# Attention probabilities of half of the keys packed two to a word before the transposing DMA, and unpacked on GpSimd

### What is the reference?

```python
q = _fq_sym(q, axis=-1); k = _fq_sym(k, axis=-1); v = _fq_sym(v, axis=2)
attn = jnp.einsum('bhqd,bhkd->bhqk', q, k)
attn = jax.nn.softmax(attn.astype(jnp.float32), axis=-1)
attn = _fq_unsigned(attn, axis=-1)      # s = max/255; clip(round(attn / s), 0, 255) * s
out = jnp.einsum('bhqk,bhkd->bhqd', attn, v)
...
x = x + jnp.tanh(g_xattn[0]) * (out @ Wp + bp)
x = x + jnp.tanh(g_ffn[0]) * _L0_ffn_ref(_layernorm(x, axis=-1), ...)   # top 4 of 32 experts + a shared one
```

### What was edited?

The first 1024 keys stay as they were (8 chunks of f16 words). The probabilities of the last 1024 keys are written as plain bytes, two neighbouring keys to a 16-bit word, so that they fill 4 chunks; the DMA turns 12 chunks. In a turned packed chunk each word holds an even key's byte and an odd key's byte. GpSimd copies them into a new tile `pU` as bf16, even and odd keys apart, with two copies for each unit, and TensorE multiplies these; the order of v's rows is changed to fit, and the corrections by 1024 are needed for the first half alone (4 for each unit). The turned tile has 5 buffers instead of 4, the heads are 7 units behind instead of 6, and the unpacking 6. The setup fills half as much of `words` and makes half of the sums of v.

```diff
-        v_corr = sb("v_corr", [P, NT // 2, D], F16)
+        v_corr = sb("v_corr", [P, NT // 4 + 1, D], F16)
...
-        NB, NW, MR = 4, 3, 8
-        words = sb("words", [P, NW, T], U16)
-        pT = sb("pT", [P, NB, NT, P], F16)
+        NB, NW, NU, MR = 5, 3, 3, 8
+        WIDE, PACKED = NT // 2, NT // 4
+        CHUNKS = WIDE + PACKED
+        words = sb("words", [P, NW, CHUNKS * P], U16)
+        pT = sb("pT", [P, NB, CHUNKS, P], F16)
+        pU = sb("pU", [P, NU, PACKED, 2, P], BF16)
...
-        LAG_X, LAG_V = 3, 6
+        LAG_X, LAG_U, LAG_V = 3, 6, 7
...
+        def keys_of(kt):
+
+            if kt < NT // 2:
+                return slice(kt * P, (kt + 1) * P)
+            c, two = divmod(kt - NT // 2, 2)
+            start = T // 2 + 2 * c * P + two
+            return slice(start, start + 2 * P - 1, 2)
...
-        def tensor_heads(u, half):
+        def tensor_heads_wide(u):
             t, h = divmod(u, H)
             cols = slice(h * HD, (h + 1) * HD)
             pe.wait_ge(p_turned[u % NB], 16 * (u // NB + 1))
             pe.wait_ge(heads_out_ok, t)
-            for kt in range(half * NT // 2, (half + 1) * NT // 2):
-                ins = nc.tensor.matmul(bank(7)[:, cols], pT[:, u % NB, kt, :], v_int[:, kt, cols],
-                                       start=(kt == 0), stop=(kt == NT - 1))
+            for kt in range(WIDE):
+                nc.tensor.matmul(bank(7)[:, cols], pT[:, u % NB, kt, :], v_int[:, kt, cols], start=(kt == 0), stop=False)
                 if kt % 2 == 0:
                     nc.tensor.matmul(bank(7)[:, cols], minus_offset[:], v_corr[:, kt // 2, cols], start=False, stop=False)
-            if half == 1:
-                ins.then_inc(heads_mm, 1)
+
+        def tensor_heads_packed(u):
+            h = u % H
+            cols = slice(h * HD, (h + 1) * HD)
+            pe.wait_ge(p_unpacked, 2 * u + 2)
+            for c in range(PACKED):
+                for two in range(2):
+                    ins = nc.tensor.matmul(bank(7)[:, cols], pU[:, u % NU, c, two, :], v_int[:, WIDE + 2 * c + two, cols],
+                                           start=False, stop=(c == PACKED - 1 and two == 1))
+            ins.then_inc(heads_mm, 1)
...
-            nc.scalar.activation(bytes_of[:, u % NW, half * (T // 2):(half + 1) * (T // 2), 0:1],
+            out = wide_bytes[:, u % NW, :, 0:1] if half == 0 else packed_bytes[:, u % NW, :].unsqueeze(2)
+            nc.scalar.activation(out,
...
-            nc.gpsimd.memset(words[:], 0x6400).then_inc(words_filled, 1)
+            nc.gpsimd.memset(words[:, :, 0:WIDE * P], 0x6400).then_inc(words_filled, 1)
...
+        def gpsimd_unpack(u, part):
+            mine = slice(part * PACKED // 2, (part + 1) * PACKED // 2)
+            pool.wait_ge(p_turned[u % NB], 16 * (u // NB + 1))
+            pool.wait_ge(heads_mm, u - NU + 1)
+            nc.gpsimd.tensor_copy(pU[:, u % NU, mine, :, :], turned_bytes[:, u % NB, mine, :, :]).then_inc(p_unpacked, 1)
...
                 if v >= 0 and v % H == H - 1:
                     gpsimd_total(v // H)
+                if 0 <= i - LAG_U < U:
+                    gpsimd_unpack(i - LAG_U, 0)
                 slot()
                 slot()
                 if i < U and i % 2 == 1:
                     gpsimd_bias(i - 1)
+                if 0 <= i - LAG_U < U:
+                    gpsimd_unpack(i - LAG_U, 1)
...
-                    nc.sync.dma_start_transpose(pT[:, a % NB, :, :], word_f16[:, a % NW, :]).then_inc(p_turned[a % NB], 16)
+                    nc.sync.dma_start_transpose(turned[:, a % NB, :, :], words[:, a % NW, :]).then_inc(p_turned[a % NB], 16)
```

More of the change, by code:

```diff
@@ L169, in build @@
         heads_out = xn
-        bytes_of = words[:].bitcast(U8).rearrange("p b (t two) -> p b t two", two=2)
-        word_f16 = words[:].bitcast(F16)
+        wide_bytes = words[:, :, 0:WIDE * P].bitcast(U8).rearrange("p b (t two) -> p b t two", two=2)
+        packed_bytes = words[:, :, WIDE * P:CHUNKS * P].bitcast(U8)
+        turned_bytes = pT[:, :, WIDE:CHUNKS, :].bitcast(U8).rearrange("p b c (q two) -> p b c two q", two=2)
+        turned = pT[:].bitcast(U16)
         hT_t = sb("hT_t", [P, C, P])
@@ L191, in build @@
         hid = room[:, R * 3 * P:R * 4 * P].rearrange("p (r f) -> p r f", r=R)
-        y_sb = room[:, R * 4 * P:R * 4 * P + NY * D].rearrange("p (r f) -> p r f", r=NY)
+        room3 = pU[:].rearrange("p b c two t -> p (b c two t)").bitcast(F32)
+        y_sb = room3[:, 0:NY * D].rearrange("p (r f) -> p r f", r=NY)
         hidT = arena[:, (E + 1) * FE:(E + 1) * FE + R * P].rearrange("p (r f) -> p r f", r=R)
@@ L252, in build @@
         p_turned = [sem(f"p_turned{n}") for n in range(NB)]
+        p_unpacked = sem("p_unpacked")
         total_out, inverse_out, scale_out, heads_out_ok = sem("total_out"), sem("inverse_out"), sem("scale_out"), sem("heads_out_ok")
@@ L355, in tensor_turn_v @@
                     ins = nc.tensor.transpose(tb[:, (2 * n + c) * P:(2 * n + c + 1) * P],
-                                              vTi[:, c, (4 * g + n) * P:(4 * g + n + 1) * P], ident_b[:])
+                                              vTi[:, c, keys_of(4 * g + n)], ident_b[:])
             ins.then_inc(v_turned, 1)
@@ L397, in tensor_setup @@
                     tensor_turn_v(n - 2)
-                if 2 + NT // 4 <= n < 2 + NT // 2:
+                if 2 + NT // 4 <= n < 2 + 3 * NT // 8:
                     tensor_sum_v(n - 2 - NT // 4)
@@ L471, in tensor_attention @@
             pe.wait_ge(item_out_dve, NI // 2)
-            pe.wait_ge(vsum_done, NT // 4)
+            pe.wait_ge(vsum_done, NT // 8)
             pe.wait_ge(iota_made, 8)
@@ L489, in tensor_attention @@
                         tensor_scores_max(i, 2 * half + 1)
-                    if v >= 0:
-                        tensor_heads(v, half)
+                    if v >= 0 and half == 0:
+                        tensor_heads_wide(v)
+                    if v >= 0 and half == 1:
+                        tensor_heads_packed(v)
                     if half == 0:
@@ L502, in tensor_experts @@
             for n in range(NB):
-                pe.wait_ge(p_turned[n], 16 * (U // NB))
+                pe.wait_ge(p_turned[n], 16 * len(range(n, U, NB)))
             pe.wait_ge(heads_out_ok, NT)
@@ L939, in vector_experts @@
             for n in range(NB):
-                dve.wait_ge(p_turned[n], 16 * (U // NB))
+                dve.wait_ge(p_turned[n], 16 * len(range(n, U, NB)))
             dve.wait_ge(heads_mm, U)
@@ L1116, in scalar_experts @@
             for n in range(NB):
-                act.wait_ge(p_turned[n], 16 * (U // NB))
+                act.wait_ge(p_turned[n], 16 * len(range(n, U, NB)))
             act.wait_ge(heads_mm, U)
```

### What did one profiled run look like?

How to read it: one execution, slowest core, us unless ns; L and a number is a source line. 1 busy time by engine, 2 the same in 40 slices (tenths; PEclk the granted TensorE clock), 3 DMA queues, 4 the chain that set the end, 5 groups by cost and what they waited for, 6 DMA issues and landing times. The chain is left out here.

```text
span 1296.5 us, 27756 instructions
## 1 busy us (share of the span) xinstructions
PE 1033.0 (80%) x9983; PEld 622.5 (48%) x9983; DVE 1002.9 (77%) x2226; ACT 801.3 (62%) x1455; POOL 553.6 (43%) x1387
## 2 busy tenths in 40 slices
PE   4888588979898897899888988887886389999700
PEld 2555334445454444454444544444444267888500
DVE  5667898988898897889878988888782677666743
ACT  0444578878787786788777887877773034555200
POOL 9153300343343343434433444344334165554476
PEclk9977799999999999999989999999896689999855
DMA  4000079999999999999999999999999035555344
GB/s 163 9 1 1 1 137 185 195 172 177 180 182 183 172 179 169 179 179 174 169 187 175 175 183 187 187 168 170 162 177 247 6 112 148 163 162 155 103 130 125
DMA packets 569083, 192.16 MB, mean 148 GB/s; under 512 B 540163, under 2 KB 558979, under 8 KB 568692
## 3 DMA queue, kind: packets, MB, share of 16 engines
q1 hardware_dynamic: 558418, 167.05, 72.2%
q0 software_dynamic: 9712, 20.95, 6.3%
q10 hardware_dynamic: 818, 2.39, 0.5%
HBM read 39.16 MB, written 16.96 MB: 43 GB/s over the span
## 5 line engine op out<-in xcount | busy, mean ns | idle before, releaser
L680 DVE TENSOR_REDUCE hmax<-banks 128x1 f32<-128x512 f32 x1024 | 653.2, 683 | 91.5 <-PE banks L406 88.2
L1077 ACT ACTIVATE words<-banks,nbias,sq 128x1024 uint8<-128x1024 f32 x512 | 614.9, 1205 | 167.5 <-DMA pT<-words 97.1
L406 PE MATMUL banks<-arena 128*128 128x512 bf16 x2048 | 564.0, 393 | 32.7 <-DVE hmax L680 23.7
L426 PE MATMUL banks<-arena,pT 128*128 128x16 bf16 x4096 | 231.1, 170 | 88.5 <-DMA pT<-words 88.3
L406 PEld LDWEIGHTS banks<-arena 128*128 128x128 bf16 x2048 | 166.0, 99 | 255.8 <-DVE hmax L680 166.0
L426 PEld LDWEIGHTS banks<-arena,pT 128*128 128x128 f16 x4096 | 211.2, 96 | 134.9 <-DMA pT<-words 113.9
L429 PE MATMUL banks<-v_corr,minus_offset 128*128 128x16 f16 x2048 | 202.2, 169 | 0.0
L429 PEld LDWEIGHTS banks<-v_corr,minus_offset 128*128 128x128 f16 x2048 | 167.5, 97 | 52.3 <-issue 5.4
L1213 POOL TENSOR_TENSOR nb_t<-umax,neg_sq 128x2 f32<-128x2 f32 x128 | 25.2, 197 | 312.1 <-DVE umax L685 282.6
L1323 POOL DMA_INDIRECT pT<-x_norm,v_corr x95 | 93.7, 987 | 68.4 <-PE banks L514 60.5
L1130 ACT ACTIVATE words<-words 128x128 f32<-128x128 f32 x111 | 34.3, 309 | 128.1 <-DVE words L954 128.1
(11 more groups left out here) (261 smaller groups left out, 1166.7 us busy)
## 6 DMA issues: line engine op xcount, KB each, us to landing
arena<-in_experts SPq DMA_DIRECT2D x33, 384.0 KB, 6.2
y_rows<-words SPq DMA_DIRECT2D x95, 128.0 KB, 1.8
pT<-words SPq DMA_TRANSPOSE x256, 5.0
x2T<-in_ctxT ACTq DMA_DIRECT2D x1, 2048.0 KB, 9.7
x_sb<-in_x SPq DMA_DIRECT2D x1, 2048.0 KB, 14.5
x_norm<-xn SPq DMA_DIRECT2D x16, 128.0 KB, 2.6
out_y<-x_sb SPq DMA_DIRECT2D x16, 128.0 KB, 2.5
pT<-x_norm,v_corr POOLq DMA_INDIRECT x95, 3.1
```

The costliest lines, as they stand in the source:

```text
L406: return nc.tensor.matmul(out, qT[:, t, h, :], kT[:, h // 2, k0:k0 + 512], start=True, stop=True)
L426: ins = nc.tensor.matmul(bank(7)[:, cols], pT[:, u % NB, kt, :], v_int[:, kt, cols], start=(kt == 0), stop=(kt == NT - 1))
L680: nc.vector.tensor_reduce(hmax[:, u % MR, m:m + 1], bank(j % 2), AX.X, ALU.max).then_inc(max_out, 1)
L1077: nc.scalar.activation(bytes_of[:, u % NW, half * (T // 2):(half + 1) * (T // 2), 0:1], banks[:, b0:b0 + 2, :].rearrange("p m (n o) -> p ( ...
```

### How long did it take before?

| | before |
|---|---|
| time, median of 3 runs | 1296.46 us (1295.86 to 1297.91) |
| the profiled execution: time, span | 1297.78 us, 1296.5 us |
| TensorE matmul busy | 1033.0 us (80%) |
| VectorE busy | 1002.9 us (77%) |
| ScalarE busy | 801.3 us (62%) |
| GpSimd busy | 553.6 us (43%) |
| transposing DMA | 256 issues, median 5.0 us from issue to landing |

### What was expected?

The prediction took the transposing DMA as the attention's bound at 3.18 us a unit, replaced after the change by GpSimd as near-bound at 3.00; 0.18 x 256 = 46 us saved gives 1250 us, range 1218 to 1308 us.

### What happened to the run time?

Run time went up by 6.6%.

| | before | after |
|---|---|---|
| time, median | 1296.16 us (1291.56 to 1297.91) | 1381.18 us (1380.02 to 1382.99) |
| ratio | | 1.066, 95% interval 1.063 to 1.069 |
| span of the profiled execution | 1296.5 us | 1381.7 us |
| GpSimd busy | 553.6 us (43%) | 841.3 us (61%) |
| last reduction of the maxima (`umax`) starts at | 975.4 us | 1054.8 us |

The account below looks back on a forecast made before the run.

Parts of the forecast that it names:

- dense stretches: GpSimd's router work in the attention comes in these; the copies will be late there, with no time added for it.
- GpSimd's average load: In the attention: 245 + 229 = 474 us, with gaps 550 to 590 us, or 2.92 to 3.1 us a unit.
- the transposing DMA: Bounds the attention before, share 1.07; 12 chunks instead of 16 need 2.39 us a unit, no longer the bound.
- all waits for the DMA: With these gone from the attention, a unit could come to about 2.87 us, worth 80 us in all.
- The price of a copy: GpSimd's copy of 512 elements in the attention: 608 ns, two a unit 1.22 us, 229 us over 188.5 units.
- The strongest way to the slow side: Strided bytes cost GpSimd about 1 us a copy, 3.6 us a unit, delaying bias and heads; about 1350 us.
- The milder form: GpSimd's waits for other engines stay on top of its work in the attention; the kernel ends near 1310 us.

### Why was the prediction wrong?

The forecast was 1250 us with a range of 1218 to 1308 and 74% for faster; the kernel took 1381 us.

- **The main cause.** GpSimd's 512 copies (304 us busy) went into a queue that runs in order and that also carries the bias, the softmax total, the normalization and the router. In two dense stretches of each query tile that queue fell behind, and TensorE, VectorE and ScalarE, in order themselves, stopped for its results. The copies cost 141 us: the kernel with all of them made, but not awaited by TensorE, took 1378.6 us, the one without them 1237.8 us. Much of this is a matter of placing: the same instructions, with the four indirect DMA issues of each query tile spread out and the steps of the softmax total one to three units earlier, took 1299.9 us instead of 1381.2 us. Whether these moves would also have made the kernel before faster no run shows.
- **The step that failed** is the one from GpSimd's average load to the pace of a unit. The prediction added 245 us of old work in 600 us, 229 us of copies and the gaps between instructions to 550 to 590 us, or 2.92 to 3.1 us a unit, and took 3.00. The load itself came out right: 405 us busy over 166.75 units is 2.43 us a unit without the gaps, against a forecast of 474/188.5 = 2.51. But an average is a bound only if the work may wait in line. The prediction named the dense stretches in which copies would be late, and priced them at nothing. The runs show what they cost. With the units taken in pairs, eight to a query tile, half of the pairs took 2.5 to 2.8 us a unit and two took 5.3 and 5.9; the average was 3.60 in the same 600 us, in which GpSimd did no work for a third of the time. With the indirect issues alone spread, the pair with 5.9 took 3.4 and the kernel 1334.8 us, 46 us less.
- **What bounded the attention before**, the transposing DMA, was read rightly in kind. Its share fell from 1.07 to 0.68, or 0.68 x 3.60 = 2.45 us of DMA a unit where 2.39 was forecast, and ScalarE's wait for the turned probabilities in 600 us from 67.1 to 0.2 us. What it was worth was put too high: the prediction held 80 us possible if all waits for the DMA went, and the kernel with 12 chunks turned and no copies gained 53 us. VectorE's wait for GpSimd's normalization grew there from 7.7 to 27.7 us in 600 us; that this is the difference is argued and was not tested.
- **The price of a copy** was right: 614 ns where the nearest row of the kernel before, a copy of two-byte elements, had 608. The strongest way to the slow side, strided bytes at 1 us a copy, did not happen, and no run shows such a price. Its sum was wrong too: 3.6 us a unit is 0.42 us more than 3.18, or 108 us over 256 units, which ends near 1404 us and not 1350. That the attention did run at 3.60 us a unit in these 600 us is a coincidence: the copies had the cheap price, and the rest was waiting. The Trainium skill, "GPSIMD Engine Reference", section 7, has reads of SBUF become dearer where the step is more than 8 bytes; here the step is 2 bytes, and the trace agrees in that the strided cast took 614 ns where the dense copy had 608.
- **The milder form**, GpSimd's waits for other engines on top of its work, at about 1310 us, had the side right and looked at the wrong waits. It is the waits of the others for GpSimd that cost. GpSimd's own wait for the next maxima was 103 us of its idle time in 600 us.
- **Contention** between the engines did not slow the two largest operations beside GpSimd: before and after, the maximum took 683 ns and the exponential 1205 and 1204 ns. The Trainium skill, "GPSIMD Engine Reference", section 8, has GpSimd share its SBUF interfaces with VectorE and puts contention down to VectorE instructions in a 2-port performance mode or with two SBUF inputs. The maximum reads one operand, from PSUM, and the trace agrees: GpSimd's busy time per unit nearly doubled beside it (1.30 to 2.43 us), and it was not slowed.

### What carries over to other kernels?

Before work is given to an engine with idle time, lay its instructions out over one period of the schedule and sum them stretch by stretch against the pace of the others; here an engine that was 43% busy before the copies was with them nearly full for 28 of the 57 us of a query tile. Then list all in-order readers of that engine's results, not only those of the new work: a wait that ends last hides the ones behind it. TensorE's wait for the copies was 81 us in 600 us of the trace, and the run that removed it alone gained 3 us. If the work must go there, spread what can come later and bring forward what others meet first: here that took the kernel from 1381.2 to 1299.9 us. It was then still no faster than the kernel before (1293.7 us beside it).

### What did the runs show of the hardware?

The transposing DMA goes with the number of chunks: 2.45 us of DMA share a unit for 12 chunks, 1.07 x 3.18 = 3.40 us for 16, a ratio of 0.72 against 0.75. A cast from bytes two bytes apart to dense bf16 costs GpSimd about what a dense two-byte copy costs (614 and 608 ns for 512 elements a partition). An indirect DMA issue occupies GpSimd for 1.04 us on average.

TensorE's granted clock was 0.97 in the 600 us before and 0.93 after. In the query tile shown it was at its upper level, 2.4 GHz, except twice. From 615 to 618 us it was 0.50, or 1.2 GHz, after TensorE had stood idle for 1.3 us (until 611.1) and 1.8 us (until 613.3); from 639 to 642 us it was 0.50 again, after the stop of 4 us. Without the copies and their stops it was 0.99 in the 600 us. How much of the 85 us is due to the clock no run isolated.
